# A recommendation tower on one core: the unit of work goes from 256 samples to one tile of 128

## The chip, the cores and the metric

One core of a Trainium2 chip. The metric is the device time of one execution in microseconds (us), as the median of three runs.

## What is computed

Per sample, 39 rows of 64 floats are taken from 39 tables, one row from each; all pairs of the 39 rows are multiplied to dot products (741 numbers); these and 16 dense features go through three layers. 512 samples.

```python
e = jnp.stack([tbl_f[ids[:, f]] for f in range(39)], axis=1)      # (512, 39, 64)
gram = jnp.einsum('bfd,bgd->bfg', e, e)
row, col = jnp.triu_indices(39, k=1)
h = jnp.concatenate([gram[:, row, col], dense_ctx], axis=1)        # (512, 757)
h = jnp.maximum(h @ W_top1 + b_top1, 0.0)                          # 512 wide
h = jnp.maximum(h @ W_top2 + b_top2, 0.0)                          # 256 wide
y = h @ W_top3                                                     # (512, 1)
```

The tables have 125,000, 12,500, 1,250 or 1,000 rows.

## The kernel before

It has two ways to fetch rows. The 18 fields with the largest tables are **gathered**: GpSimd issues one indirect DMA for each field and each tile of 128 samples (line 300), 72 in all, one behind the other; each brings 128 rows of 256 B into `emb`, samples on the partitions. The other 21 fields (`ONE_HOT`, smallest tables first, so twelve of 1,000 rows and nine of 1,250) are **looked up**: SP loads the whole table (`load_table`, a ring of four), VectorE splits it into three bf16 parts and makes a 0/1 matrix by comparing with the ids (`prepare_hot`), which ScalarE places (`place_ids`) and SP loads (`load_ids_lot`); TensorE multiplies the two (`look_up`, line 437: 48 matmuls for 1,000 rows, 60 for 1,250). `take_set` copies the result of four such fields from PSUM to `embT`.

`embT` holds the rows transposed, 64 dimensions by samples, on both partition halves. In this kernel the unit is a **super** of two tiles: tile 0 of a super lies on partitions 0 to 63, tile 1 on 64 to 127. A gathered field of both tiles lies side by side in `emb`, and one transpose of 128 by 128 (`turn`, line 453) puts both where they belong; a turn has three or four fields, there are five turns for a super, and ScalarE copies each out with one instruction (`take_turned`). `turn_ps` is a single buffer, so a turn waits for the copy of the one before.

`gram(u)` then multiplies pairs of samples (64 pairs for each partition half, 6 to a PSUM bank, 11 batches); ScalarE copies the batches of the lower half out, VectorE those of the upper (`take_grams`). A **repack** of six DMAs for each unit of 128 samples puts the upper triangle on the partitions of `zT` (line 232): SP issues those of units 0, 1 and 2, GpSimd that of unit 3. The layers follow for each unit (`layer1`, `layer2`, `layer3`, lines 486, 499, 506).

The order of it all is one list, `STEPS`, which TensorE, VectorE and ScalarE each walk from the front, taking their own part of each step. The first super's turns stand between the look-ups 0 to 15; the second's first turn after look-up 19; then gram 0, two turns, the layers of unit 0 with the last two turns between, gram 1, the layers of units 1, 2 and 3. The weights of layer 1 lie over the 0/1 matrices, so SP loads them after the last look-up (line 279). The small weights and the dense features are loaded behind table 8 (`W2_AFTER`), the dense ones in eight DMAs.

Of the kernel before, what the change touches and what calls it, by code (L numbers as in the profile page):

```python
# [5 lines left out]
DIM = 64  # L6
# [4 lines left out]
SUPERS = TILES // 2  # L11
GW = 2 * FIELDS
PER_BANK = 512 // GW
GRAM_BATCHES = -(-PAIRS // PER_BANK)
# [3 lines left out]
UNITS = 2 * SUPERS  # L18
# [6 lines left out]
GROUP_SIZES = [4, 4, 4, 3, 3]  # L25
# [62 lines left out]
def hots(first, last):  # L88
    return [("hot", s) for s in range(first, last + 1)]


def turns(u, *groups):
# [10 lines left out]
assert sorted(TURNS) == [(u, k) for u in range(SUPERS) for k in range(GROUPS)]  # L103
# [20 lines left out]
def dlrm_kernel(nc, tables, ids, ids_hot, denseT, w1, b1, w2, b2, w3, eye, zeros, out):  # L124
# [5 lines left out]
    with ExitStack() as ctx:  # L130
# [6 lines left out]
        def sem(name):  # L137
# [87 lines left out]
        def repack(eng, v, blocks):  # L225

            u, s = v // 2, v % 2
            for h in range(2):
                eng.wait_ge(gram_out[h], GRAM_BATCHES * (u + 1))
# [336 lines left out]
```

## Time and profile before

| | |
|---|---|
| median of three runs | 150.87 us (150.02 to 153.61) |
| profiled execution | 151.85 us |
| its span, first to last instruction | 150.0 us |
| mean granted TensorE clock | 0.966 |
| TensorE matmul busy | 133.4 us (89%), 1984 records |
| TensorE weight load busy | 122.5 us (82%) |
| VectorE, ScalarE, GpSimd busy | 78.3 (52%), 63.2 (42%), 80.4 us (54%) |
| DMA | 18.45 MB, mean 123 GB/s |

The span is what the trace shows; the profiled execution's time is 1.85 us longer, and 0.98 us above the median. Busy shares are means over three different stretches: look-ups to 79 us, then gram and layers of the first super, then those of the second. The clock is a share of 2.4 GHz.

### The profile page before, as it was taken

How to read it: one execution, taken by the hardware profiler on the slowest of the kernel's cores; microseconds unless marked ns; L12 is line 12 of the kernel's file. 1: busy time of each engine (PE TensorE's matmuls, PEld its weight loads, DVE VectorE, ACT ScalarE, POOL GpSimd, SP SyncE). 2: the span in 40 equal slices, each digit the busy share in tenths (PEclk: the TensorE clock that was granted, in tenths of full speed). 3: DMA queues.
4: the chain of work that ended last, by engine and by line, in shares of the span. 5: the costliest groups of instructions: out<-in, count | busy, mean ns of one | idle time of the engine just before them, and what ended most of it. 6: DMA issues, size and time to landing. Idle time of an engine off the chain costs nothing.

```text
span 150.0 us, 4561 instructions
## 1 busy us (share of the span) xinstructions
PE 133.4 (89%) x1984; PEld 122.5 (82%) x1984; DVE 78.3 (52%) x159; ACT 63.2 (42%) x116; POOL 80.4 (54%) x84
## 2 busy tenths in 40 slices
PE   6769999489999799999997994099979999999994
PEld 2269999479999699999996983099959999799892
DVE  5899999909999999979203652000016630000000
ACT  3587376036458471640044655001356631313312
POOL 1477877778778788787777777774000036000000
PEclk9999999978999999999999999857999999999999
DMA  4996685686569664631116812451000017100000
GB/s 110 314 321 220 180 240 129 160 286 202 200 202 265 184 203 139 184 113 27 26 31 200 342 34 69 102 136 38 4 0 4 0 33 170 41 4 0 0 0 5
DMA packets 12563, 18.45 MB, mean 123 GB/s; under 512 B 3587, under 2 KB 6978, under 8 KB 12415
## 3 DMA queue, kind: packets, MB, share of 16 engines
q1 hardware_dynamic: 9823, 15.08, 31.8%
q0 software_dynamic: 2576, 2.81, 9.0%
q10 hardware_dynamic: 144, 0.26, 0.9%
q8 instruction: 16, 0.26, 0.7%
q14 instruction: 4, 0.03, 0.1%
HBM read 16.36 MB, written 0.00 MB: 109 GB/s over the span
## 4 chain that ended last, share of the span: by engine, by line
PE 58%; POOL 20%; DMA 8%; issue 7%; SPq 3%; ACT 2%; DVE 0%
POOL emb L300 20%; PE wide_ps L486 19%; PE gram_ps L437 18%; PE gram_ps L468 14%; DMA emb<-tbl,idx 4%; DMA idx<-ids 3%; SPq L232 3%; PE head_ps L499 3%; PE wide_ps L499 2%; PE turn_ps L453 1%; DMA zT<-shared 1%; PE head_ps L506 1%; ACT embT L346 1%; ACT h L390 1%; DVE shared L314 0%
## 5 line engine op out<-in xcount | busy, mean ns | idle before, releaser
L300 POOL DMA_INDIRECT emb<-tbl,idx x72 | 76.1, 1057 | 26.1 <-issue 21.6
L437 PE MATMUL gram_ps<-hot_words,shared 125*64 125x256 bf16 x1116 | 64.1, 277 | 2.2 <-DVE shared L332 2.2
L437 PEld LDWEIGHTS gram_ps<-hot_words,shared 125*64 125x64 bf16 x1116 | 61.5, 112 | 4.4 <-DVE hot_words L328 2.8
L328 DVE TENSOR_SCALAR hot_words<-chunk_of 125x1024 bf16<-125x1024 f16 x93 | 34.6, 435 | 0.0
L486 PE MATMUL wide_ps<-zT,hot_words 128*128 128x128 f32 x224 | 29.0, 294 | 5.1 <-DMA zT<-shared 5.1
L486 PEld LDWEIGHTS wide_ps<-zT,hot_words 128*128 128x128 f32 x224 | 28.1, 209 | 5.8 <-issue 5.5
L373 ACT ACTIVATE chunk_of<-shared,first_row 125x512 f16<-125x512 int32 x42 | 27.3, 716 | 10.7 <-DMA shared<-ids_hot 10.7
L468 PE MATMUL gram_ps<-embT 64*78 64x78 f32 x512 | 20.8, 232 | 1.6 <-ACT embT L346 0.7
L468 PEld LDWEIGHTS gram_ps<-embT 64*78 64x78 f32 x512 | 19.3, 146 | 3.3 <-issue 1.2
L314 DVE COPY grams<-gram_ps 78x468 f32<-78x468 f32 (+1 forms) x11 | 6.9, 627 | 23.7 <-PE gram_ps L468 23.6
L322 DVE TENSOR_TENSOR shared<-shared 125x512 f32<-125x512 f32 (+1 forms) x21 | 15.5, 740 | 6.1 <-DMA shared<-tbl 6.1
L383 ACT ACTIVATE h<-wide_ps,b_sb 128x128 f32<-128x128 f32 x16 | 5.9, 368 | 27.7 <-PE wide_ps L486 27.7
L332 DVE TENSOR_TENSOR shared<-shared 125x512 f32<-125x512 f32 (+1 forms) x21 | 15.5, 737 | 0.0
L346 ACT ACTIVATE embT<-gram_ps 128x512 f32<-128x512 f32 (+1 forms) x12 | 6.8, 635 | 19.6 <-PE gram_ps L437 19.6
L232 POOL DMA_DIRECT2D zT<-grams x6 | 3.9, 658 | 19.1 <-DVE grams L314 19.1
L314 DVE COPY shared<-gram_ps 78x468 f32<-78x468 f32 (+1 forms) x11 | 6.9, 627 | 11.8 <-PE gram_ps L468 11.0
L346 ACT ACTIVATE embT<-turn_ps 128x512 f32<-128x512 f32 (+1 forms) x10 | 6.3, 631 | 11.4 <-PE turn_ps L453 11.4
L453 PE MATMUL turn_ps<-ident,emb 128*128 128x128 f32 x36 | 6.0, 284 | 4.2 <-DMA emb<-tbl,idx 3.3
L453 PEld LDWEIGHTS turn_ps<-ident,emb 128*128 128x128 f32 x36 | 3.8, 141 | 6.1 <-issue 4.6
L346 ACT ACTIVATE shared<-gram_ps 78x468 f32<-78x468 f32 (+1 forms) x11 | 6.3, 577 | 4.8 <-PE gram_ps L468 4.1
L346 ACT ACTIVATE grams<-gram_ps 78x468 f32<-78x468 f32 (+1 forms) x11 | 6.4, 577 | 4.5 <-PE gram_ps L468 4.5
L514 PE MATMUL gram_ps<-h 128*128 128x512 bf16 x16 | 5.0, 484 | 1.5 <-DVE h L335 1.5
(19 smaller groups left out, 31.6 us busy)
## 6 DMA issues: line engine op xcount, KB each, us to landing
shared<-ids_hot SPq DMA_DIRECT2D x9, 512.0 KB, 5.5
shared<-tbl SPq DMA_DIRECT2D x12, 224.0 KB
shared<-tbl SPq DMA_DIRECT2D x9, 280.0 KB
hot_words<-w SPq DMA_DIRECT2D x1, 1792.0 KB
emb<-tbl,idx POOLq DMA_INDIRECT x72, 2.5
shared<-ids_hot SPq DMA_DIRECT2D x2, 256.0 KB
w_sb<-w SPq DMA_DIRECT2D x1, 512.0 KB
shared<-tbl SPq DMA_DIRECT2D x12, 26.0 KB
```

Of the source, the lines that this page charges most:

```text
L232: eng.dma_start(zT[at:at + rows, u, 0:n, TILE * s:TILE * (s + 1)], src).then_inc(repacked[v], 16)
L300: pool.indirect_dma_start(out=emb[:, DIM * row:DIM * (row + 1)], out_offset=None, in_=tables[ORDER[f]], in_offset=bass.IndirectOffsetOnAxi ...
L314: copy(grams[u][:, :, at:at + len(pr)], src).then_inc(gram_out[h], 1)
L322: nc.vector.tensor_tensor(parts[:, i, 1, 0:kc, :], parts[:, i, 0, 0:kc, :], upper[:, i, 0, 0:kc, :, 1], ALU.subtract).then_inc(second_made, 1)
L328: ins = nc.vector.tensor_scalar(hot[:, s % AHEAD, k:kc:kc // 2, :], chunk_of[:, s % AHEAD, :, :], float(k), None, ALU.is_equal)
L332: nc.vector.tensor_tensor(parts[:, i, 2, 0:kc, :], parts[:, i, 1, 0:kc, :], upper[:, i, 1, 0:kc, :, 1], ALU.subtract).then_inc(parts_made, 1)
L346: return nc.scalar.activation(dst, src, ACT.Copy)
L373: nc.scalar.activation(chunk_of[:, s % AHEAD, half, :], ids_all[0:TP, n % LOT_RING, s - LOTS[n][0], :], ACT.Identity, bias=first_row[:, ki ...
L437: ins = nc.tensor.matmul(gram_ps[g % 2][DIM * h:DIM * h + DIM, at:at + 256].rearrange("d (u b) -> d u b", u=SUPERS), upper[:, i, a, k, :, ...
L453: ins = nc.tensor.transpose(turn_ps[:, TILE * j:TILE * (j + 1)], emb[:, at:at + 2 * DIM], ident[:, :])
L468: ins = nc.tensor.matmul(gram_bank(q, h)[0:GW, GW * c:GW * (c + 1)], pair, pair, start=True, stop=True)
L486: ins = nc.tensor.matmul(l1_ps(m), w1_sb[:, c, 128 * m:128 * (m + 1)], zT[:, v // 2, c, TILE * (v % 2):TILE * (v % 2 + 1)], start=(c == 0) ...
```

## The change

The unit becomes one tile of 128 samples, from the gathers to the layers, and its two halves of 64 samples lie on the two partition halves.

- 19 fields are gathered (76 gathers), 20 looked up. A tile's gathers are in groups of 8, 8 and 3 fields.
- A transpose now takes two fields of one tile: 128 samples by 2 x 64 dimensions. What comes out has the two fields on the two partition halves, and `take_turned` sorts it: for each of the two fields' halves `e` and each half of the samples `h` one copy of 64 partitions. Turns after the last look-up have `e` = 1 taken by VectorE, the others are all ScalarE's. There are twelve turns with 40 transposes.
- `take_set` is one copy for all four tiles.
- There are four grams of 32 pairs a half, in six batches of 6, 6, 5, 5, 5, 5.
- A repack of a tile is 12 DMAs (six for each of the two samples of a pair), with runs of 64 samples where there were 128. SP issues those of tiles 0, 1 and 2 and half of tile 3's, GpSimd the other half.
- The dense features come in four DMAs.
- `STEPS` is written anew. After the last look-up: turn (2, 0), grams 0 and 1, turns (2, 1) and (2, 2), gram 2, the layers of tiles 0 and 1 with turns of tile 3 behind them, gram 3, the layers of tiles 2 and 3.

```diff
-GROUP_SIZES = [4, 4, 4, 3, 3]
+BATCH_PAIRS = [6, 6, 5, 5, 5, 5]
+GROUP_SIZES = [8, 8, 3]
...
-STEPS = (hots(0, 3) + turns(0, 0) + hots(4, 6) + turns(0, 1) + hots(7, 9) + turns(0, 2) + hots(10, 12) + turns(0, 3)
-         + hots(13, 15) + turns(0, 4) + hots(16, 19) + turns(1, 0) + hots(20, 20)
-         + [("gram", 0)] + turns(1, 1, 2) + [("l1", 0, 0), ("l1", 0, 1), ("l2", 0)] + turns(1, 3) + [("l3", 0)]
-         + turns(1, 4) + [("gram", 1)]
-         + [("l1", 1, 0), ("l1", 1, 1), ("l2", 1), ("l3", 1)]
+STEPS = (hots(0, 5) + turns(0, 0) + hots(6, 8) + turns(0, 1) + hots(9, 10) + turns(0, 2) + hots(11, 13) + turns(1, 0)
+         + hots(14, 16) + turns(1, 1) + hots(17, 17) + turns(1, 2) + hots(18, 19) + turns(2, 0)
+         + [("gram", 0), ("gram", 1)] + turns(2, 1, 2) + [("gram", 2)]
+         + [("l1", 0, 0), ("l1", 0, 1), ("l2", 0), ("l1", 1, 0), ("l3", 0), ("l1", 1, 1), ("l2", 1)]
+         + turns(3, 0, 1) + [("l3", 1)] + turns(3, 2) + [("gram", 3)]
          + [("l1", 2, 0), ("l1", 2, 1), ("l2", 2), ("l1", 3, 0), ("l3", 2), ("l1", 3, 1), ("l2", 3), ("l3", 3)])
...
+def odd_on_dve(t, k):
+    return STEPS.index(("turn", t, k)) > STEPS.index(("hot", HOTS - 1))
...
-            for at, rows, g0, n in blocks:
-                src = grams[u][FIELDS * s:FIELDS * s + rows, FIELDS * s + g0:FIELDS * s + g0 + n, :]
-                eng.dma_start(zT[at:at + rows, u, 0:n, TILE * s:TILE * (s + 1)], src).then_inc(repacked[v], 16)
+            for at, rows, g0, n in BLOCKS:
+                src = grams[t][FIELDS * s:FIELDS * s + rows, FIELDS * s + g0:FIELDS * s + g0 + n, :]
+                eng.dma_start(zT[at:at + rows, t, 0:n, PAIRS * s:PAIRS * (s + 1)], src).then_inc(done, 16)
...
-            repack(sp, 0, BLOCKS)
-            repack(sp, 1, BLOCKS)
-            repack(sp, 2, BLOCKS)
+            for t in range(TILES - 1):
+                repack(sp, t, 0, repacked[t])
+                repack(sp, t, 1, repacked[t])
+            repack(sp, TILES - 1, 0, repacked[TILES - 1])
...
+        def take_turned(copy, eng, t, k, e, done):
+            eng.wait_ge(turned, TURNS.index((t, k)) + 1)
+            n = group_pairs(k)
+            at, count = GROUP_AT[k] + n * e, min(n, GROUP_SIZES[k] - n * e)
+            src = turn_ps[DIM * e:DIM * e + DIM, 0:TILE * count].rearrange("d (f h b) -> d h b f", h=2, b=HALF)
+            for h in range(2):
+                ins = copy(embT_bf[DIM * h:DIM * h + DIM, t, :, at:at + count], src[:, h])
+            ins.then_inc(done, 1)
...
-                for u in range(SUPERS):
-                    ins = copy(embT_bf[:, u, :, at:at + len(fields)], src[:, u])
-                ins.then_inc(set_out, 1)
+                copy(embT[:, :, :].rearrange("p t (b f) -> p (t b) f", f=FIELDS)[:, :, at:at + len(fields)], src)\
+                    .then_inc(set_out, 1)
...
-                for j in range(GROUP_SIZES[k]):
-                    at = DIM * emb_row(u, GROUP_AT[k] + j, 0)
-                    ins = nc.tensor.transpose(turn_ps[:, TILE * j:TILE * (j + 1)], emb[:, at:at + 2 * DIM], ident[:, :])
+                for j in range(group_pairs(k)):
+                    width = DIM * min(2, GROUP_SIZES[k] - 2 * j)
+                    at = DIM * (t * GATHER_FIELDS + GROUP_AT[k] + 2 * j)
+                    ins = nc.tensor.transpose(turn_ps[0:width, TILE * j:TILE * (j + 1)], emb[:, at:at + width], ident[:, :])
```

## Rows read from the trace of the kernel before

**Rows 1.** Chain that ended last, 44 us on: start us, us, what.

```profile
44.60 6.17 DMA emb<-tbl,idx
...
79.10 0.65 ACT embT L346 x2
...
95.45 1.94 DMA zT<-shared
...
121.09 6.45 PE wide_ps L486 x56
...
130.22 6.45 PE wide_ps L486 x56
...
138.51 3.13 PE wide_ps L486 x28
```

**Rows 2.** TensorE's timeline, 5 to 130 us: start us, us, engine, line, operation, count.

```profile
20.03 8.05 PE L437 MATMUL gram_ps<-hot_words,shared 125*64 125x256 bf16 x144
30.56 0.63 PE L453 MATMUL turn_ps<-ident,emb 128*128 128x128 f32 x4 [2.48 <-DMA emb<-tbl,idx]
31.12 9.72 PE L437 MATMUL gram_ps<-hot_words,shared 125*64 125x256 bf16 x144
...
50.91 0.52 PE L453 MATMUL turn_ps<-ident,emb 128*128 128x128 f32 x3 [0.83 <-DMA emb<-tbl,idx]
...
75.59 3.47 PE L437 MATMUL gram_ps<-hot_words,shared 125*64 125x256 bf16 x60
79.80 10.68 PE L468 MATMUL gram_ps<-embT 64*78 64x78 f32 x256 [0.73 <-ACT embT L346]
...
97.53 9.25 PE L486 MATMUL wide_ps<-zT,hot_words 128*128 128x128 f32 x56 [5.06 <-DMA zT<-shared]
```

**Rows 3.** Stretches: us, busy PE, PEld, DVE, ACT, POOL, clock, DMA share, GB/s.

```profile
32.00:34.00 2.00, 2.00 (x22) 1.76 (x20) 0.00 (x0) 1.03 (x2) 1.43 (x2) 0.50 1.03 332
72.00:76.00 4.00, 4.00 (x70) 3.63 (x66) 0.30 (x1) 0.89 (x2) 2.88 (x4) 1.00 0.13 28
98.00:100.00 2.00, 2.00 (x11) 2.00 (x10) 0.00 (x0) 0.00 (x0) 1.39 (x3) 0.50 0.57 160
125.00:127.00 2.00, 2.00 (x20) 2.00 (x20) 0.00 (x0) 0.37 (x1) 1.23 (x3) 1.00 0.83 166
```

**Rows 4.** GpSimd's timeline: the gathers numbered 46, 57 and 72, then repack.

```profile
69.16 1.50 POOL L300 DMA_INDIRECT emb<-tbl,idx  x1 [0.31 <-issue]
...
83.59 0.95 POOL L300 DMA_INDIRECT emb<-tbl,idx  x1 [0.30 <-issue]
...
102.32 0.94 POOL L300 DMA_INDIRECT emb<-tbl,idx  x1 [0.30 <-issue]
122.37 3.86 POOL L232 DMA_DIRECT2D zT<-grams  x6 [19.10 <-DVE grams L314]
```

**Rows 5.** SP's queue, 24 to 130 us.

```profile
25.76 3.03 SPq L276 DMA_DIRECT2D zT<-denseT  x8
...
29.24 1.79 SPq L249 DMA_DIRECT2D shared<-tbl  x4
...
91.09 10.38 SPq L232 DMA_DIRECT2D zT<-shared  x12
121.70 5.51 SPq L232 DMA_DIRECT2D zT<-grams  x6
```

**Rows 6.** VectorE's timeline: the longest wait for a table.

```profile
34.05 0.69 DVE L322 TENSOR_TENSOR shared<-shared 125x512 f32<-125x512 f32 x1 [4.16 <-DMA shared<-tbl]
...
36.66 0.68 DVE L322 TENSOR_TENSOR shared<-shared 125x512 f32<-125x512 f32 x1
```

**Rows 7.** Groups by line, shapes apart: busy us, mean ns, idle before.

```profile
L486 PEld LDWEIGHTS wide_ps<-zT,hot_words 128*128 128x128 f32 x224 | 28.1, 209 | 5.8 <-issue 5.5 <-DMA zT<-grams 0.2
...
L346 ACT ACTIVATE embT<-turn_ps 128x512 f32<-128x512 f32 x6 | 4.1, 675 | 8.8 <-PE turn_ps L453 8.8
...
L346 ACT ACTIVATE embT<-gram_ps 128x128 f32<-128x128 f32 x2 | 0.6, 428 | 2.2 <-PE gram_ps L437 2.2
```

More of the change, by code:

```diff
@@ L10 @@
 PAIRS = TILE // 2
-SUPERS = TILES // 2
+HALF = TILE // 2
 GW = 2 * FIELDS
-PER_BANK = 512 // GW
-GRAM_BATCHES = -(-PAIRS // PER_BANK)
+HALF_PAIRS = PAIRS // 2
+BATCH_PAIRS = [6, 6, 5, 5, 5, 5]
+GRAM_BATCHES = len(BATCH_PAIRS)
+assert sum(BATCH_PAIRS) == HALF_PAIRS and max(BATCH_PAIRS) * GW <= 512
 DENSE = 16
@@ L293, in _ @@
             pool.wait_ge(ids_in, 16)
-            for u in range(SUPERS):
+            for t in range(TILES):
                 for k in range(GROUPS):
-                    for f in range(GROUP_AT[k], GROUP_AT[k] + GROUP_SIZES[k]):
-                        for h in range(2):
-                            at = (2 * u + h) * FIELDS + f
-                            row = emb_row(u, f, h)
-                            pool.indirect_dma_start(
-                                out=emb[:, DIM * row:DIM * (row + 1)], out_offset=None, in_=tables[ORDER[f]],
-                                in_offset=bass.IndirectOffsetOnAxis(ap=idx[:, at:at + 1], axis=0),
-                            ).then_inc(gathered[u][k], 16)
@@ L304, in _ @@
-            pool.wait_ge(zt_cleared, 1)
-            repack(pool, UNITS - 1, BLOCKS)
-        def take_grams(copy, eng, u, h):
+                    for i in range(GROUP_SIZES[k]):
+                        at = t * FIELDS + GROUP_AT[k] + i
+                        row = emb_row(t, k, i)
+                        pool.indirect_dma_start(
+                            out=emb[:, DIM * row:DIM * (row + 1)], out_offset=None, in_=tables[ORDER[GROUP_AT[k] + i]],
+                            in_offset=bass.IndirectOffsetOnAxis(ap=idx[:, at:at + 1], axis=0),
+                        ).then_inc(gathered[t][k], 16)
@@ L339, in _ @@
                     prepare_hot(step[1])
+                elif step[0] == "turn" and odd_on_dve(*step[1:]):
+                    take_turned(nc.vector.tensor_copy, dve, step[1], step[2], 1, turn_out[1])
                 elif step[0] == "gram":
@@ L393, in take_l3 @@
                 act.wait_ge(l3_done, v + 1)
[L394 to L395 removed]
+                copy(y[:, TILE * v:TILE * (v + 1)], y_ps).then_inc(y_out, 1)
             load_ids_lot(act, 0)
@@ L412, in _ @@
                 elif step[0] == "turn":
-                    take_turned(*step[1:])
+                    t, k = step[1:]
+                    take_turned(copy, act, t, k, 0, turn_out[0])
+                    if not odd_on_dve(t, k):
+                        take_turned(copy, act, t, k, 1, turn_out[0])
                 elif step[0] == "gram":
@@ L441, in look_up, with turn @@
                 ins.then_inc(hot_done, 1)
-            def turn(u, k):
-                n = TURNS.index((u, k))
+            def turn(t, k):
+                n = TURNS.index((t, k))
                 if n == 0:
```

108 lines of the change are left out of this document (57 added, 51 removed).

## The prediction

> **What bounds the kernel now.** I read the chain of waits first [rows 1]. Up to about 51 us it runs through the gathers and ends with a landing of 6.17 us, for which TensorE waited; from there on it is TensorE's matmuls, with three breaks: the copy of the last looked-up set (0.65 us), a repack landing (1.94 us) and, last, the layers of two units one behind the other, from 130.22 us on. TensorE's own timeline [rows 2] gives the breaks their price. It waited 2.48 and 0.83 us for gathers, 0.73 us for the set, 5.06 us for the repack of unit 0. Two of these waits cost twice: after the first, the same 144 look-up matmuls took 9.72 us, not 8.05, and after the last, a layer 1 took 9.25 us, where the chain has 9.13 us for layer 1, layer 2 and layer 3 together of a later unit (121.09 to 130.22). The stretches show why [rows 3]: the granted clock was 0.50, TensorE's lower level of 1.2 GHz, at 32 to 34 and at 98 to 100 us. So the bound is TensorE's order of work from the first look-up to the end, some 9 us of waits and 4.5 us of slow clock in it. What comes after a gram depends on who is late: the gathers, at one per 1.25 to 1.4 us on GpSimd [rows 4], or SP's repack queue [rows 5].
>
> I count two stages: A up to the first gram matmul (79.80 us before), B from there to the end (70.2 us before).
>
> **Stage A, part by part.**
> - One field fewer is looked up: its 60 matmuls went from 75.59 to 79.06 us on TensorE, behind them only the last set's copy. Minus 3.47 us [rows 2].
> - The turns stand later against the gathers. A gather is one instruction for 128 rows in both kernels, so gather n of after can be read off gather n of before. The second turn needs 16 gathers, which TensorE had at 30.56 us; now two look-ups more (96 matmuls, 5.4 us) stand ahead of it and it is reached at 28.1 + 5.4 = 33.5 us. The wait of 0.83 us was for gather 30, landed at 44.60 + 6.17 = 50.8 us; near that time now stands turn (1, 0), which needs 27. Minus 2.48, minus 0.83, and the slow clock behind the first of them, 9.72 − 8.05 = minus 1.67 us.
> - What is late next there: VectorE. It waited 4.16 us for the table of look-up 9 [rows 6], while TensorE waited for its turn. SP issued that table, the first of four pieces, at 29.24 us, behind eight issues of the dense part that took 3.03 us (25.76 on) [rows 5]. Four of the eight are gone, so the table comes at about 32.3 us instead of 34.05, and with one preparation of 2.6 us (34.05 to 36.66) behind it look-up 9 can start at about 35.0, where TensorE arrives at 34.1. Plus 1.0 us; the bounds are 0 and 2.6 (the table no earlier than before). After it VectorE and TensorE go at about the same pace, 2.7 us for 48 matmuls (8.05 / 3).
> - Turns: 20 transposes instead of 18 stand ahead of the end of the look-ups, plus four for tile 2 (four took 0.63 us). Plus 0.3 us.
> - ScalarE now takes a turn out in four copies of 64 partitions by 256 (two once VectorE takes the odd ones). No row has this shape: between 0.43 us (128 elements) and 0.675 (512) [rows 7], so about 0.5, some 1.9 us a turn for 0.675 before. ScalarE was busy for 42% of the span; the next turn on TensorE is over 5 us away. Nothing, as long as that distance is there; bounds 0 and 1.2 us for the next place_ids.
> - Look-ups now end at 75.0 − 4.98 + 1.0 + 0.3 = 71.3 us. Turn (2, 0) needs 46 gathers. Gather 46 was issued at 69.16 us and DMA was lightly used in that part (0.13 [rows 3]); the shortest landing is 2.3 to 2.5 us after issue, so 71.7 us: plus 0.4 us, with bounds of 0 and 4 (the landing of 6.17 us). The last set's copy is one of 1,024 elements, estimated from rows 7 at 1.1 us; it runs beside this turn and replaces 0.65 us of copies.
>
> Sum of A: −3.47 − 2.48 − 0.83 − 1.67 + 1.0 + 0.3 + 0.4 = −6.75; the first gram starts at about 73.05 us.
>
> **Stage B.** A gram of one tile is half of the 10.68 us of the gram of two [rows 2]; it has six batches for five and a half, which I put at 0.1 us: 5.4 each.
> - Grams 0 and 1: 10.8.
> - Turns (2, 1) and (2, 2), each behind the copies of the one before: transposes 0.6 + 0.3, two copies one behind the other 0.9 and 0.65, hand-overs 0.5: 3.0. Gather 57 was issued at 83.59 us and lands 2.5 later, at 86.1, or up to 0.9 earlier, since VectorE's work, beside which a gather takes 1.4 us for 1.25, ends sooner; the copy ends at 85.5. Bounds 0 and 0.6 more, taken as 0.
> - Gram 2: 5.4. Layers 1 and 2 of tile 0: 8.3 (130.22 to 138.51). Repack 0 hides: 12 issues, at 10.38 / 12 = 0.865 us each [rows 5], begin 6.0 us after the first gram's start; the last lands 1.94 after its issue, 17.5 us after that start, and TensorE comes at 19.2.
> - Repack 1 ends 24 issues after the same point, 6.0 + 23 × 0.865 + 1.94 = 27.8 us; TensorE comes at 27.5. Wait 0.3.
> - Layers 1 and 2 of tile 1 with layer 3 of tile 0 between: 8.85 (138.51 on, without its end).
> - Turns (3, 0), (3, 1), (3, 2), with two waits for copies: 3.9. All 76 gathers [rows 4] are issued by 102.32 + 4 × 1.25 = 107.3 us and landed by 110, TensorE comes to them at about 110 to 113.
> - Gram 3: 5.4, and the layers of tile 2: 8.3. Under them lies repack 3, six issues on SP and six on GpSimd (3.86 us there). Before, the same twelve after a gram that ended at 121.1 released unit 2 with a short wait of 0.2 us [rows 7] at 130.15: 9.0 us, where the cover is now 8.3. Wait 0.7.
> - The last unit and the store, 138.51 to 150.0: 11.5.
>
> Sum of B: 10.8 + 3.0 + 5.4 + 8.3 + 0.3 + 8.85 + 3.9 + 5.4 + 8.3 + 0.7 + 11.5 = 66.45 us. What left it, against 70.2: the 5.06 us wait, 2.8 us of slow clock (9.25 − 6.45, the latter the row of the chain at 121.09), against some 4 us of added turns and waits. Span 73.05 + 66.45 = 139.5 us, 10.5 less. The profiled execution had a span of 150.0 and a time of 151.85 us, 1.0 above the median of 150.87: 141.3 for such an execution, 140.3 for a median (150.87 − 10.5, rounded down).
>
> **A size of descriptor.** A repack DMA now moves 256 B pieces where it moved 512 B pieces, as many per DMA, and there are twice as many DMAs. At 125 to 127 us, with nothing but repacks in flight, 0.83 of 16 engines moved 166 GB/s, which is 41 ns for one 512 B piece. At 72 to 76 us, with nothing but gathers, 0.13 moved 28 GB/s, which is 19 ns for one 256 B piece [rows 3]. A tile has 1,746 pieces, so 2.1 us of all engines at 19 ns and 4.5 us at 41, under 10.4 us of issue. I take this as hidden.
>
> The Trainium skill (DMA: Bandwidth & Descriptors, Specifications) asks for at least 512 B per transfer and says that below this the engines read, modify and write. By that rule the repacks, not the gathers, would be the dear small pieces. The rows on gathers of 256 B do not show such a surcharge, but these read HBM.
>
> **Rivals.**
> 1. The clock falls in a thin stretch. The two turn blocks of B have 0.9 to 1.5 us of TensorE work in 3.0 and 3.9 us, and a wait of 2.48 us before was followed by the lower clock. For: that row. Against: the waits of 0.83 and 0.73 us at 50 and 79 us were not, and the two blocks are broken into waits of that kind. Price 1.67 to 2.8 us for each: 142 to 145 us. Chance 0.24.
> 2. Feeding. The table comes as late as before (+1.6), gather 46 lands late (+2 or so): 141.5 to 144. Chance 0.13.
> 3. Small pieces cost double, 82 ns. Then a tile takes 8.9 us of engine time, close to SP's pace; where SP and GpSimd issue together (5.5 us) the last repack ends about 3.4 us later, and repack 1 about 1: 144.7 us. The Trainium skill's rule above (DMA: Bandwidth & Descriptors) would act in this way. Chance 0.06.
> 4. Slower than before: SP's queue. 24 issues in a row stand ahead of tile 1's layers, and six more ahead of the last tile's. At a price of x per issue the waits grow by 24 and 6 times (x − 0.865), so from 0.865 + 10.5 / 30 = 1.22 us on the change loses; at 1.3 us it costs 30 × 0.435 = 13 us, 153 us. For: beside GpSimd's the six took 5.51 us, 0.92 each, already more than the twelve that stood alone. Against: 0.865 and 0.92 are far from 1.22, and the descriptors per issue are as many as before. Chance 0.02.
> 5. The change does not do what it says: tile by tile work starts earlier, but nothing of the end moves, as the gathers, four more, hold the last tile. The last is needed at about 113 us and has 3 us to spare, so they would have to end 11 us later: the 30 from gather 46 on at 1.28 + 0.37 = 1.65 us each, where 26 took 33.16 us before; 148 us. Chance 0.03.
>
> **How the numbers follow.** The forecast, 138 to 142 us around 140.3, has 0.52. All but rivals 4 and 5 end below 147.85, which is 2% under the median; 2% is also about what a measurement of this kernel can tell, as its three runs lie between 150.02 and 153.61. The range of 137.5 to 145.0 takes in the bounds of the feed and of gather 46 and rivals 1 to 3, and leaves out some 0.15. The low end is the sum without its waits and added hand-overs (−2.8). Faster 0.94, same 0.03, slower 0.03.
>
> **What would show it.** In the changed profile: no wait for gathers on TensorE before 60 us, a short one for VectorE at look-up 9; first gram at 72 to 74 us; layer 1 of tile 0 starts without a wait and at full clock; 36 repack issues on SP near 0.87 us each; a wait under 1 us ahead of tile 1 and of tile 3. It is wrong if the granted clock falls below 1 after 60 us, if the look-ups end after 74 us, or if a repack wait is over 2 us.

## The result and the profile after

| | before | after |
|---|---|---|
| median | 150.63 us (10 runs, 149.44 to 153.61) | 144.6 us (10 runs, 140.92 to 148.01) |
| ratio | | 0.9423, interval 0.9364 to 0.9482 |
| profiled execution, span | 151.85, 150.0 us | 142.0, 139.9 us |
| granted clock of the profiled execution | 0.966 | 1.0 |

The executions of the changed kernel spread more than those of the kernel before, and the mean granted clock of an execution goes with its time: with the profiled ones there are twelve, six at 1.0 with 140.9 to 143.2 us, one at 0.988 with 144.9, three at 0.976 with 144.4 to 146.2, two at 0.965 with 147.3 and 148.0. The ratio compares only executions within 1.5% of their kernel's fastest, for the changed kernel four, all at full clock; that of the two medians is 0.960.

So there are two results. The path of work is close to the forecast: the span of the profile is 139.9 us, the sum said 139.5. The median is 4.3 us above the forecast of 140.3, inside the range and 0.4 us under its upper end. More than half of that goes with the clock (rival 1), but not all: the six executions at full clock have a median of 142.3 us, 2.0 above the forecast.

The look-ups and turns on TensorE in the changed kernel (line 461 for 437 before, 480 for 453, 497 for 468, 519 for 486), its timeline, answering to [rows 2]:

```profile
33.03 0.66 PE L480 MATMUL turn_ps<-ident,emb 128*128 128x128 f32 x4
35.57 5.46 PE L461 MATMUL gram_ps<-hot_words,shared 125*64 125x256 bf16 x96 [1.88 <-DVE shared L360]
...
72.29 0.66 PE L480 MATMUL turn_ps<-ident,emb 128*128 128x128 f32 x4
73.61 5.77 PE L497 MATMUL gram_ps<-embT 64*78 64x78 f32 x134 [0.67 <-ACT embT L376]
79.85 5.12 PE L497 MATMUL gram_ps<-embT 64*78 64x78 f32 x122 [0.47 <-issue]
...
86.58 0.41 PE L480 MATMUL turn_ps<-ident,emb 128*128 128x128 f32 x2 [1.02 <-ACT embT L376]
87.87 5.38 PE L497 MATMUL gram_ps<-embT 64*78 64x78 f32 x128 [0.88 <-ACT embT L376]
93.18 6.52 PE L519 MATMUL wide_ps<-zT,hot_words 128*128 128x128 f32 x56
...
101.37 3.30 PE L519 MATMUL wide_ps<-zT,hot_words 128*128 128x128 f32 x28
...
111.81 0.63 PE L480 MATMUL turn_ps<-ident,emb 128*128 128x128 f32 x4 [1.01 <-ACT embT L376]
...
113.44 0.41 PE L480 MATMUL turn_ps<-ident,emb 128*128 128x128 f32 x2 [0.48 <-ACT embT L376]
114.73 5.34 PE L497 MATMUL gram_ps<-embT 64*78 64x78 f32 x128 [0.88 <-ACT embT L376]
120.00 6.52 PE L519 MATMUL wide_ps<-zT,hot_words 128*128 128x128 f32 x56
```

The wait of 2.48 us for gathers ahead of the second turn (33.03) is gone, and a wait of 1.88 us for VectorE at look-up 9 (35.57) stands in its place; the 96 matmuls behind it took 5.46 us, full clock in this execution. The first gram starts at 73.61. Layer 1 of tile 0 (93.18) follows gram 2 without a wait, and so do those of tiles 1 (101.37) and 2 (120.00). What is left behind the look-ups are waits for copies, 1.02 and 0.88, then 1.01, 0.48 and 0.88 us, and a break of 0.47 us at the start of gram 1 (after 134 of 256 matmuls) that the profile puts down to nothing.

SP's queue, answering to [rows 5], and VectorE's longest wait, answering to [rows 6]:

```profile
24.75 1.40 SPq L293 DMA_DIRECT2D zT<-denseT  x4
...
26.59 2.62 SPq L269 DMA_DIRECT2D shared<-tbl  x4
...
79.68 20.41 SPq L252 DMA_DIRECT2D zT<-shared  x24
100.19 25.31 SPq L252 DMA_DIRECT2D zT<-grams  x18
```

```profile
32.73 0.69 DVE L350 TENSOR_TENSOR shared<-shared 125x512 f32<-125x512 f32 x1 [3.17 <-DMA shared<-tbl]
```

The dense part takes 1.40 us for 3.03, the table of look-up 9 is issued at 26.59 for 29.24 and lands at 32.73 for 34.05: a gain of 2.65 us at the issue and 1.3 at the landing (taken as the time at which VectorE starts on it). 24 repack issues took 20.41 us, 0.85 each.

### The profile page after: what moved, and what is told of

Its sections match the earlier page's. It is cut to its first block, busy times and chain, and to the rows that moved or that the text cites. A ratio compares the mean times of both kernels' runs of the same rounds, so it can differ in the third digit from the quotient of the medians.

```text
span 139.9 us, 4502 instructions
## 1 busy us (share of the span) xinstructions
PE 127.3 (91%) x1928; PEld 116.5 (83%) x1928; DVE 80.0 (57%) x166; ACT 69.7 (50%) x135; POOL 83.5 (60%) x88
## 4 chain that ended last, share of the span: by engine, by line
PE 78%; DMA 7%; ACT 4%; SPq 4%; DVE 4%; issue 2%
PE gram_ps L461 35%; PE wide_ps L519 18%; PE gram_ps L497 15%; DMA shared<-tbl 7%; ACT embT L376 4%; PE turn_ps L480 3%; PE head_ps L532 3%; PE wide_ps L532 3%; DVE hot_words L356 2%; SPq L269 1%; PE head_ps L539 1%; SPq L293 1%; DVE shared L360 1%; DVE shared L350 1%; SPq L288 0%
## 5 line engine op out<-in xcount | busy, mean ns | idle before, releaser
L461 PE MATMUL gram_ps<-hot_words,shared 125*64 125x256 bf16 x1056 | 59.4, 273 | 3.7 <-DVE shared L360 3.7
L461 PEld LDWEIGHTS gram_ps<-hot_words,shared 125*64 125x64 bf16 x1056 | 56.8, 110 | 6.0 <-DVE hot_words L356 4.5
L376 ACT ACTIVATE embT<-turn_ps 64x256 f32<-64x256 f32 (+2 forms) x36 | 13.7, 382 | 11.6 <-PE turn_ps L480 11.1
L332 DVE COPY embT<-turn_ps 64x256 f32<-64x256 f32 (+1 forms) x12 | 4.7, 388 | 25.6 <-PE turn_ps L480 25.5
L376 ACT ACTIVATE embT<-gram_ps 128x1024 f32<-128x1024 f32 x5 | 6.0, 1192 | 8.6 <-PE gram_ps L461 8.5
L342 DVE COPY grams<-gram_ps 78x390 f32<-78x390 f32 (+1 forms) x12 | 7.0, 587 | 5.3 <-PE gram_ps L497 3.7
L342 DVE COPY shared<-gram_ps 78x390 f32<-78x390 f32 (+1 forms) x12 | 7.0, 587 | 4.7 <-PE gram_ps L497 4.4
L376 ACT ACTIVATE grams<-gram_ps 78x390 f32<-78x390 f32 (+1 forms) x12 | 6.5, 545 | 5.7 <-PE gram_ps L497 4.2
L480 PE MATMUL turn_ps<-ident,emb 128*128 128x128 f32 (+1 forms) x40 | 6.9, 286 | 2.5 <-ACT embT L376 2.5
L376 ACT ACTIVATE shared<-gram_ps 78x390 f32<-78x390 f32 (+1 forms) x12 | 6.5, 544 | 4.7 <-PE gram_ps L497 4.4
```

Source lines behind the costliest of these rows:

```text
L342: copy(grams[t][:, :, at:at + len(pr)], src).then_inc(gram_out[h], 1)
L376: return nc.scalar.activation(dst, src, ACT.Copy)
L461: ins = nc.tensor.matmul(gram_ps[g % 2][DIM * h:DIM * h + DIM, at:at + 256].rearrange("d (t b) -> d t b", t=TILES), upper[:, i, a, k, :, 1 ...
L480: ins = nc.tensor.transpose(turn_ps[0:width, TILE * j:TILE * (j + 1)], emb[:, at:at + width], ident[:, :])
```

## The experiments

Twelve kernels ran. "Clock" is the mean granted clock of an execution; a "fall" is a stretch at the lower level. One behind a turn block lowers the mean by about 0.012: where a profile shows one (e1) it is 0.988, where it shows two (e3) 0.976. Behind long waits it lasts longer (0.966 for the two of the kernel before), so the mean alone does not give the number of falls.

**Where the clock falls.** The first four look for the place. The filler is this, `fills` being a count per step:

```diff
             for step in STEPS:
+                for _ in range(fills.get(step, 0)):
+                    nc.tensor.matmul(wide_ps[0][:, 256:384], eye_bf[:, 0:128], eye_bf[:, 128:256], start=True, stop=True)
                 if step[0] == "hot":
```

*e1_fill9*: `fills = {("hot", 9): 26}`.

> The changed kernel with 26 small idle matmuls (128 columns, bf16, into unused PSUM columns, read by nobody) on TensorE ahead of look-up 9, where it waited 1.88 us for VectorE. The question is where the granted clock falls in those executions of the changed kernel that took 143 to 148 us (mean clock 0.965 to 0.988), while those with a clock of 1.0 took 140.9 to 142.6. Theory A, the wait at look-up 9 lets the clock fall, as the wait of 2.48 us did in the kernel before: with the filler no execution has a clock under 1 and the median goes from 144.6 to 141.5 us. Theory B, the turn blocks after 84 and 110 us do it (rival 1 of the prediction): the filler here changes nothing, half of the executions stay at 0.965 to 0.988, median 143.5 to 145.5.

Measured: median 143.66 us (6 runs, 142.79 to 144.53), ratio 0.9544 (0.9472 to 0.9617). One of six executions had a clock of 1.0, three had 0.988, two 0.976. Theory A has failed as the only cause: with no wait of that length at look-up 9 the clock still fell, and the profiled execution shows where, at gram 2:

```profile
86.68 0.41 PE L480 MATMUL turn_ps<-ident,emb 128*128 128x128 f32 x2 [1.02 <-DVE embT L332]
87.94 6.60 PE L497 MATMUL gram_ps<-embT 64*78 64x78 f32 x128 [0.85 <-ACT embT L376]
```

The waits are those of the changed kernel, 1.02 and 0.85 us for 1.02 and 0.88, and gram 2 took 6.60 us for 5.38.

*e2_fill_turns*: `fills = {("gram", 0): 8, ("gram", 1): 5, ("turn", 2, 2): 14, ("gram", 2): 12, ("turn", 3, 1): 14, ("turn", 3, 2): 6, ("gram", 3): 12}`.

> The changed kernel with 5 to 14 such idle matmuls ahead of each wait behind the look-ups (grams 0, 1, 2, 3 and turns (2,2), (3,1), (3,2)), 71 in all, at about 56 ns each about as long as the waits that they fill. Theory B (turn blocks): the clock is 1.0 in all executions, median 141 to 142. Theory A (look-up 9): unchanged, median 143.5 to 145.5 with clocks of 0.965 to 0.988 in half of them. If both places do it, the median lies between, at about 143.

Measured: median 142.94 us (142.43 to 145.01), ratio 0.9477 (0.9397 to 0.9557). Four of six had a clock of 1.0, two 0.988, where theory B had all six at 1.0; where those two fell is not known. Against one of six in e1, the clock seems to answer to the fillers in the turn blocks more than to the one at look-up 9; the median hardly does (0.7 us, inside the intervals).

This profile holds a second lesson. Its order of work up to look-up 9 is that of the changed kernel, and yet TensorE waited 1.00 us there, not 1.88, because the table came sooner:

```profile
31.98 0.69 DVE L350 TENSOR_TENSOR shared<-shared 125x512 f32<-125x512 f32 x1 [2.29 <-DMA shared<-tbl]
```

In the five profiles whose steps are the same up to there the wait is 1.00 (e2), 1.22 (e4), 1.77 (e6), 1.88 and 2.19 us (e7): it varies by over a microsecond from one execution to the next.

e2's timeline ahead of tile 1's layers shows how little slack the repack has:

```profile
101.88 3.39 PE L519 MATMUL wide_ps<-zT,hot_words 128*128 128x128 f32 x28 [0.31 <-DMA zT<-shared]
```

*e3_late_small*: the small loads behind the last table.

```diff
-W2_AFTER = 8
+W2_AFTER = HOTS - 1
```

> The changed kernel with the small loads (weights of layer 2 and 3, biases, dense features) behind the last table instead of behind table 8, so that SP does not issue them ahead of table 9. The prediction's step: table 9 is late because SP is busy with those issues for some 4 us. If so, VectorE's wait of 3.17 us for it and TensorE's 1.88 us at look-up 9 go, the first gram starts at 71.5 to 72 us instead of 73.6, the span is 137.9 to 138.3, and by theory A the clock stays at 1.0 as well: median 139.5 to 140.5. By theory B the median is 142 to 143.5 with low clocks in half of the executions. Rival: table 9 is late because the DMA engines are full with tables and ids (share 0.8 to 1.0 there); then the wait shrinks by 1 us at most.

Measured: median 143.55 us (142.88 to 144.47), ratio 0.9524 (0.9453 to 0.9596); no execution at 1.0. TensorE's timeline of e3_late_small:

```profile
34.24 5.43 PE L461 MATMUL gram_ps<-hot_words,shared 125*64 125x256 bf16 x96
...
73.05 0.63 PE L480 MATMUL turn_ps<-ident,emb 128*128 128x128 f32 x4 [2.16 <-DMA emb<-tbl,idx]
73.61 5.77 PE L497 MATMUL gram_ps<-embT 64*78 64x78 f32 x134
...
86.36 0.41 PE L480 MATMUL turn_ps<-ident,emb 128*128 128x128 f32 x2 [1.02 <-DVE embT L332]
87.62 6.61 PE L497 MATMUL gram_ps<-embT 64*78 64x78 f32 x128 [0.85 <-ACT embT L376]
...
115.88 6.73 PE L497 MATMUL gram_ps<-embT 64*78 64x78 f32 x128 [0.84 <-ACT embT L376]
```

The first half of the expectation holds: no wait at look-up 9 (34.24). The second does not. The look-ups end at 70.9 us and TensorE waits 2.16 us for gather 46, issued at 69.92; the first gram starts at 73.61, to the hundredth where it did with the wait. So in the changed kernel the look-ups ran level with the gathers at that point, and what the table's wait cost is not to be had without moving turn (2, 0). The rows also show both falls: 6.61 us for gram 2 and 6.73 for gram 3 behind the turn blocks, where the changed kernel has 5.38 and 5.34. The stretches of the two kernels say the same (columns as in [rows 3]):

```profile
85.00:87.00 2.00, 0.75 (x6) 0.27 (x3) 1.41 (x4) 1.35 (x4) 1.70 (x2) 1.00 0.24 44
...
89.00:91.00 2.00, 2.00 (x35) 2.00 (x34) 1.01 (x2) 0.81 (x2) 1.55 (x2) 0.50 0.33 65
...
116.00:118.00 2.00, 2.00 (x35) 2.00 (x36) 0.39 (x1) 0.46 (x1) 0.00 (x0) 0.53 0.00 0
```

```profile
85.00:87.00 2.00, 0.97 (x6) 0.49 (x6) 1.42 (x3) 1.35 (x3) 1.60 (x2) 1.00 0.22 44
...
89.00:91.00 2.00, 2.00 (x54) 1.86 (x51) 1.52 (x3) 1.36 (x3) 1.70 (x2) 1.00 0.29 68
...
116.00:118.00 2.00, 2.00 (x54) 1.86 (x51) 1.53 (x3) 1.36 (x3) 0.00 (x0) 1.00 0.00 0
```

0.50 and 0.53 in the one, 1.00 in the other, behind turn blocks of nearly the same length (2.94 and 2.96 us for the first).

*e5_late_and_fill*: both edits, e3's and e2's.

> The small loads behind the last table and the idle matmuls in the waits behind the look-ups, both. Each theory of the clock gives 1.0 in all executions here; span 137.9 to 138.5, median 139.5 to 140.5. If some executions are still at a lower clock, it falls at a third place, and its rows show where.

Measured: median 142.68 us (141.89 to 145.85), ratio 0.9456 (0.9388 to 0.9525). Four of six at 1.0, one at 0.988, one at 0.976. The profiled one, at 0.988, fell at the third place, the wait for gather 46:

```profile
73.35 1.05 PE L480 MATMUL turn_ps<-ident,emb 128*128 128x128 f32 x4 [2.76 <-DMA emb<-tbl,idx]
...
75.18 6.13 PE L497 MATMUL gram_ps<-embT 64*78 64x78 f32 x128
```

2.76 us of waiting, and the gram behind it took 6.13 us. So taking one wait away can bring another place up. It need not: e3 waited 2.16 us at the same place, and its gram took no longer than the changed kernel's.

**What the turn copies and SP's issues are worth.**

*e4_act_turns*:

```diff
 def odd_on_dve(t, k):
-    return STEPS.index(("turn", t, k)) > STEPS.index(("hot", HOTS - 1))
+    return False
```

> The changed kernel with all turn copies on ScalarE, as before the last look-up, none on VectorE. Each copy of a turn behind the look-ups takes two copies more (0.84 us for 64 by 256, about 0.6 for one field). On the path lie four such copies of (2,1), (2,2), (3,0), (3,1), (3,2), that is 3 x 0.84 + 2 x 0.6 = 3.7 us, and the turn blocks get longer and emptier. If nothing else happens: span 143.6 at full clock, and theory B says that the clock falls in every execution at one or both blocks, each 1.2 to 1.4 us: median 146.5 to 149. If the waits for copies were covered by gathers or repacks anyway: median below 145.5.

Measured: median 150.51 us (10 runs, 146.25 to 152.29), ratio 0.9748 (0.967 to 0.9827). The profiled execution has a span of 146.1 us with two falls (clock 0.977):

```profile
87.11 0.44 PE L480 MATMUL turn_ps<-ident,emb 128*128 128x128 f32 x2 [1.78 <-ACT embT L376]
88.94 6.89 PE L497 MATMUL gram_ps<-embT 64*78 64x78 f32 x128 [1.38 <-issue]
...
119.41 6.86 PE L497 MATMUL gram_ps<-embT 64*78 64x78 f32 x128 [1.38 <-issue]
```

Waits of 1.78 and 1.38 us for 1.02 and 0.88 (the profile puts only the first down to a copy), and both grams slow: 6.89 and 6.86 us. Without the 3.0 us of the falls the span is 143.1, 3.2 over the changed kernel's; its first gram started 0.6 us sooner, so the path term is 3.8 us, 3.7 expected. Of it 3.4 us lie in the two turn blocks, the rest in grams 0 and 1. The median lies 8.5 us above the changed kernel's execution at full clock (142.0), and path and two falls make 6.2 of it. The clocks of the ten are 0.943 to 0.988, seven of them below the profiled one's, so in most executions the clock was low for longer; whether in more places or longer in one, no profile shows. The lower end of the theory held, its upper end (149) was too low.

*e7_double_issue*: SP issues `repack`'s 12 DMAs of tile 0 again into a scratch tile, ahead of tile 1's. Nothing reads that tile.

> The changed kernel in which SP issues the 12 repack DMAs of tile 0 a second time, into a tile that nothing reads, ahead of those of tile 1. It measures the price of an SP issue and how much slack the repack of tile 1 has (the prediction: a wait of 0.3 us already; the profile of the changed kernel: no wait). If issues are the bound (0.85 us each) and there is no slack: layer 1 of tile 1 waits 9.5 to 10.5 us, the clock falls in it (plus 2 to 3 us), the span is 151 to 153, slower than the kernel before: the mechanism of rival 4. If the DMA engines have room and issues overlap, or SP has several us to spare: span under 146.

Measured: median 155.95 us (4 runs, 153.9 to 158.33), ratio 1.0303 (1.0201 to 1.0406): slower than the kernel before. Its queue and its timeline:

```profile
92.60 10.01 SPq L307 DMA_DIRECT2D scratch<-shared  x12
102.72 9.64 SPq L254 DMA_DIRECT2D zT<-shared  x12
```

```profile
36.18 7.10 PE L469 MATMUL gram_ps<-hot_words,shared 125*64 125x256 bf16 x96 [2.19 <-DVE shared L368]
...
113.48 6.08 PE L527 MATMUL wide_ps<-zT,hot_words 128*128 128x128 f32 x28 [9.52 <-DMA zT<-shared]
```

12 issues took 10.01 us, and TensorE waited 9.52 us for the repack of tile 1: issue time goes to the path one to one, with half a microsecond of slack. The layer behind took 6.08 us for 3.30. So rival 4's mechanism is real, and only its price per issue (0.85, not 1.22) kept it away. This execution also fell at look-up 9, where it waited 2.19 us (7.10 us for 96 matmuls), and in gram 3 (6.86 us for 5.34); with these its span of 156.4 us is above the 151 to 153 expected.

**Undoing parts.**

*e10_dense_eight*: the changed kernel with the dense features in eight DMAs, `for h in range(2)` over halves of 64 samples, as before.

> The changed kernel with the dense features in eight DMAs, as before, not four. The prediction has table 9 late by SP's issues ahead of it: four more are 1.5 us. Expected by that: TensorE's wait at look-up 9 is 3.0 to 3.6 us instead of 1.88, the clock falls behind it as in the kernel before and in its variant with later turns (9.72 us for 144 matmuls instead of 8.05), first gram at 75.0 to 77 us instead of 73.6, median 146 to 148. If the landing is bound by full DMA engines instead, the wait stays at 1.5 to 2.3 us and nothing changes: median 143 to 145.

Measured: median 144.82 us (4 runs, 142.86 to 146.92), ratio 0.9611 (0.9491 to 0.973).

```profile
36.64 7.10 PE L462 MATMUL gram_ps<-hot_words,shared 125*64 125x256 bf16 x96 [2.69 <-DVE shared L361]
...
76.22 5.77 PE L498 MATMUL gram_ps<-embT 64*78 64x78 f32 x134 [0.67 <-ACT embT L377]
```

The profile has the wait at 2.69 us, less than the 3.0 expected, 7.10 us behind it, and the first gram 2.6 us later. That bears the mechanism out only in part: SP issued the table at 28.55 us for 26.59, but VectorE had it at 33.79, where with four dense DMAs it had it at 31.98 (e2) to 33.51 (e1). The median is below the 146 to 148 expected and does not differ from the changed kernel's 144.6: four runs can't part them.

*e6_18_gathered*: `GROUP_SIZES = [8, 8, 2]`, look-up 20 behind 19.

> The changed kernel with 18 fields gathered and 21 looked up, as before the change (a tile's third group has two fields). It prices the swap of one field alone: the 21st look-up is 60 matmuls, 3.4 us, and stands on the path behind look-up 19. Prediction's term (3.47 us on the path, nothing given back by four gathers fewer): first gram at 76.7 to 77.4 us, span 3.0 to 3.5 us longer than the changed kernel's at like clock, 142.5 to 143.5 at full clock, median 145.5 to 148. Rival (the gathers bind what follows, so fewer of them give part of it back): span under 142 at full clock.

Measured: median 146.05 us (4 runs, 144.9 to 150.43), ratio 0.9756 (0.9627 to 0.9886). First gram at 76.18 us, 2.57 later, not 3.1 or more: the last turn began 3.08 us later, but the last set now has one field, and gram 0 no longer waits 0.67 us for its copy. The profiled span is 143.2 with one fall (gram 2 took 6.82 us for 5.38), 141.8 without it: below 142, as the rival had it, though not by its reason, since TensorE waited for no gather here. The median is inside the 145.5 to 148 expected.

*b1_before_late_turns*: the kernel before with its first super's turns later.

```diff
-STEPS = (hots(0, 3) + turns(0, 0) + hots(4, 6) + turns(0, 1) + hots(7, 9) + turns(0, 2) + hots(10, 12) + turns(0, 3)
-         + hots(13, 15) + turns(0, 4) + ...
+STEPS = (hots(0, 3) + turns(0, 0) + hots(4, 8) + turns(0, 1) + hots(9, 11) + turns(0, 2) + hots(12, 14) + turns(0, 3)
+         + hots(15, 15) + turns(0, 4) + ...
```

> The kernel BEFORE with only the order of the first super's turns moved: the second turn behind look-up 8 instead of 6, the third behind 11, the fourth behind 14 instead of 12. It tests the terms of stage A alone: the waits of 2.48 and 0.83 us for gathers and the 1.67 us of slow clock should go, and a wait for VectorE at look-up 9 of 2 to 2.6 us should come, since the eight dense issues stay ahead of table 9. Prediction's theory (the clock fell for the wait for gathers): first gram at 77.0 to 77.8 us instead of 79.80, median 148 to 149 against 150.6. Rival (any wait of such a length lets the clock fall, so the one at look-up 9 does it too): first gram at 78.5 to 79.3, median 149.5 to 150.5.

Measured: median 152.58 us (4 runs, 151.66 to 153.73), ratio 1.015 (1.0064 to 1.0237).

```profile
37.57 9.72 PE L437 MATMUL gram_ps<-hot_words,shared 125*64 125x256 bf16 x144 [2.65 <-DVE shared L332]
...
80.12 10.51 PE L468 MATMUL gram_ps<-embT 64*78 64x78 f32 x256 [0.74 <-ACT embT L346]
```

The rival was right and did not go far enough. 2.65 us of waiting for VectorE, then 9.72 us for the 144 matmuls, the figure of the kernel before to the hundredth, and a first gram at 80.12 for 79.80. The wait changed its name and kept its price. The median is above both theories' ranges.

*b2_before_late_both*: b1's order and `W2_AFTER = HOTS - 1`.

> The kernel BEFORE with both: the first super's turns later, and the small loads behind the last table. The first alone gave nothing, since the wait at look-up 9 took the place of the wait for gathers. If that wait is all that was in the way: no wait at look-up 9, no low clock before 90 us, first gram at 74.5 to 75.8 us instead of 79.8, and the wait for the repack of unit 0 and its slow clock as before, so median 146 to 147.5 against 150.8. It then tells how much of the change's gain needs neither tiles of 128 nor another split of the fields. If gathers bind it (turn (1,0) needs 44): first gram at 76 to 78, median 148 to 149.5.

Measured: median 148.62 us (10 runs, 146.28 to 151.12), ratio 0.9858 (0.9784 to 0.9932). No wait and no low clock at look-up 9, first gram at 77.83 us. My order had put turn (0, 4) too early in it, which waited 3.24 us for gather 36; that is the part missing from 75, and the rival in the expectation (gathers bind it) is what came:

```profile
59.37 0.52 PE L453 MATMUL turn_ps<-ident,emb 128*128 128x128 f32 x3 [3.24 <-DMA emb<-tbl,idx]
59.81 13.29 PE L437 MATMUL gram_ps<-hot_words,shared 125*64 125x256 bf16 x240
```

Behind this wait, the longest at any turn in these profiles, the clock did not fall: the 240 matmuls took 13.29 us, as they did in the kernel before, and the granted clock is 1.00 in every stretch from 50 to 66 us. A long wait does not bring the lower clock each time.

The two edits gave 2.4 us of median over the 151.0 of the kernel before as it ran beside them (ratio 0.9858), with units of 256 samples and the old split of the fields. So part of the changed kernel's gain needs neither.

**A version that beats both.** *e8_spread* moves the turns of tiles 2 and 3 between other work, and has e3's edit as well:

```diff
-         + hots(14, 16) + turns(1, 1) + hots(17, 17) + turns(1, 2) + hots(18, 19) + turns(2, 0)
-         + [("gram", 0), ("gram", 1)] + turns(2, 1, 2) + [("gram", 2)]
-         + [("l1", 0, 0), ("l1", 0, 1), ("l2", 0), ("l1", 1, 0), ("l3", 0), ("l1", 1, 1), ("l2", 1)]
-         + turns(3, 0, 1) + [("l3", 1)] + turns(3, 2) + [("gram", 3)]
+         + hots(14, 16) + turns(1, 1) + hots(17, 17) + turns(1, 2) + hots(18, 19)
+         + [("gram", 0)] + turns(2, 0) + [("gram", 1)] + turns(2, 1, 2) + [("gram", 2)]
+         + [("l1", 0, 0), ("l1", 0, 1), ("l2", 0)] + turns(3, 0) + [("l1", 1, 0), ("l3", 0), ("l1", 1, 1)]
+         + turns(3, 1) + [("l2", 1)] + turns(3, 2) + [("l3", 1), ("gram", 3)]
...
-W2_AFTER = 8
+W2_AFTER = HOTS - 1
```

> The changed kernel with the small loads behind the last table, and turns spread out: turn (2,0) between grams 0 and 1, turn (3,0) behind layer 2 of tile 0, turn (3,1) behind layer 1 of tile 1, turn (3,2) behind its layer 2. Then the look-ups' early end is not given back to gather 46, the waits for copies in front of gram 3 (about 2.4 us) are covered by layers, and only the block (2,1), (2,2) is left, which is bound by gather 57, landing at 85.5 to 86. Expected: first gram at 71.7 to 72.3 us, gram 2 at 87 to 87.5, gram 3 ending 2 to 2.5 us earlier than 120.1, span 137 to 138 at full clock; clock under 1 in at most half of the executions, median 139.5 to 141.5. Rival (the order matters little because the gathers or SP's repacks bind tile 3): span 139.5 or more.

Measured: median 139.47 us (6 runs, 138.37 to 141.37), ratio 0.9223 (0.9156 to 0.9291), below the changed kernel's interval. Clocks 1.0 twice, 0.988 or 0.987 three times, 0.975 once: four of six below 1, where at most half had been expected. The two at full clock took 138.4 and 138.7 us, the changed kernel's six 140.9 to 143.2.

```profile
72.38 5.38 PE L497 MATMUL gram_ps<-embT 64*78 64x78 f32 x128 [1.25 <-ACT embT L376]
...
78.27 5.37 PE L497 MATMUL gram_ps<-embT 64*78 64x78 f32 x128
...
86.20 0.41 PE L480 MATMUL turn_ps<-ident,emb 128*128 128x128 f32 x2 [1.97 <-DMA emb<-tbl,idx]
87.49 6.60 PE L497 MATMUL gram_ps<-embT 64*78 64x78 f32 x128 [0.88 <-ACT embT L376]
...
113.05 5.34 PE L497 MATMUL gram_ps<-embT 64*78 64x78 f32 x128 [0.20 <-ACT embT L376]
118.33 6.52 PE L519 MATMUL wide_ps<-zT,hot_words 128*128 128x128 f32 x56
```

Gram 3 starts at 113.05 with a wait of 0.20 us, for 114.73 with 0.88; grams 0 and 1 are closed up; the one thin block left waits 1.97 us for gather 57, and the fall is there (6.60 us). The span of 138.2 is 0.2 over what I had put for full clock, with a fall of 1.2 in it.

*e9_spread_fill*: e8 with `fills = {("gram", 0): 14, ("turn", 2, 2): 14, ("gram", 2): 12, ("gram", 3): 6}`.

> The spread version (late small loads, turns between other work), which has a median of 139.5 us with clocks of 0.975 to 1.0, plus 46 idle matmuls in the waits that are left: ahead of gram 0, turn (2,2), gram 2 and gram 3. If the thin block (2,1), (2,2) is what lets the clock fall there, the clock is 1.0 in all executions, the span 136.5 to 137.3, median 138.3 to 139.0. If executions with 0.988 remain, the fillers are too short for that block (turn (2,2) waits 1.97 us for gather 57) or it falls elsewhere: median 139 to 140.

Measured: median 139.06 us (6 runs, 138.37 to 140.05), ratio 0.9308 (0.9254 to 0.9362), on another chip than e8; the clock was 1.0 in all six. The timeline of its block (14 more fillers stand ahead of the first row):

```profile
85.40 0.41 PE L480 MATMUL turn_ps<-ident,emb 128*128 128x128 f32 x2 [1.12 <-DMA emb<-tbl,idx]
85.64 0.83 PE L552 MATMUL wide_ps<-ident 128*128 128x128 bf16 x12
86.65 5.34 PE L497 MATMUL gram_ps<-embT 64*78 64x78 f32 x128 [0.18 <-ACT embT L376]
```

The fillers keep the clock: idle matmuls in 1.8 of the 3.8 us between grams, and gram 2 at 5.34 us. e8's and e9's medians and ratios can't be told apart; what e9 shows is the clock and a narrower spread.

## Why the prediction was right, and where it was not

- *The bound is TensorE's order of work.* Right: the sum 139.5 us against a span of 139.9. That it is so close is in part luck. Stage A came 0.6 us late, grams 0 and 1 and the second turn block took 0.6 and 0.5 us more; the waits of 0.3 and 0.7 for repacks did not come.
- *From span to median.* The step that was mis-sized. The median was put 0.8 us above the span, since the kernel before had been profiled 1.0 above its median; here the profiled execution took 2.1 us more than its span and lies 2.6 below the median. Of the 4.3 us between forecast and median, 0.4 are the span's, 1.3 this step's, and 2.6 lie between the profiled execution at full clock and the median. The range held, narrowly: three of the ten executions are above its end of 145.0.
- *Stage A, 73.05 us.* 73.61 measured, and two terms were off that cancel in part. The wait at look-up 9 was put at 1.0 and measured 1.88 (1.00 to 2.19 in the five profiles with the same steps up to there, so the term was inside what one execution or another shows): SP issued the table at 26.6, but it took 6.1 us to land where it had taken 4.8, with a DMA share of 1.00 and 0.99 at 28 to 32 and 32 to 36 us, and look-ups began 0.3 us sooner. The wait for gather 46 was put at 0.4 and was none, because the look-ups came later; e3 shows that the two lie one behind the other and only the later counts. "A wait for gathers goes, and a small wait for VectorE comes" was right by its size and wrong by its reading: I took the 1.67 us of slow clock as bound to the gathers and struck it out. b1, e7 and e10 show it behind waits for VectorE at look-up 9 too (2.65, 2.19, 2.69); the changed kernel's own 1.88 us passed in the profiled execution, and so did b2's 3.24 us for a gather. Turns moved alone gain nothing (b1). That the four dense issues less are what keeps the wait short enough is likely by e10, and not shown.
- *One field fewer looked up, 3.47 us.* Nearly: 2.57 at the first gram (e6). Most of the remainder is the last set's copy, which grows from one field's to four fields': 1.2 us, of which 0.67 stood on the path and which I had taken as hidden by the turn.
- *Grams 5.4 us each.* 11.36 us for the first two, from start to end (73.61 to 84.97), 0.56 over; of it 0.47 is the break that the profile puts down to nothing. Then 5.38 and 5.34.
- *Turn blocks 3.0 and 3.9.* 2.9 (84.97 to 87.87) and 4.4 (110.37 to 114.73), from the end of the work before to the gram. A copy of 64 by 256 took 0.42 us, not 0.5; the second block has three hand-overs between engines, and I had allowed for two.
- *Repacks hide, waits of 0.3 and 0.7.* None. The prediction's 36 issues on SP were a slip: by its own change they are 42 (three tiles of 12, and six). And the slack is small: e2 waited 0.31 us ahead of tile 1, and e7's 12 issues of 10.01 us came out as a wait of 9.52.
- *Pieces of 256 B cost no more.* Right. At 123 to 125 us, SP and GpSimd issuing repacks in both kernels:

```profile
123.00:125.00 2.00, 2.00 (x20) 2.00 (x19) 0.00 (x0) 0.69 (x2) 2.00 (x4) 1.00 0.66 177
```

```profile
123.00:125.00 2.00, 2.00 (x20) 2.00 (x19) 0.00 (x0) 0.37 (x1) 2.00 (x4) 1.00 0.55 138
```

  0.66 of the engines for 177 GB/s in pieces of 512 B is 31 ns each, 0.55 for 138 GB/s in pieces of 256 B is 16 ns. (The same 512 B piece came to 41 ns at 125 to 127 us in the prediction, so the figure is rough.) Half the piece, half the time: the rule of the Trainium skill (DMA: Bandwidth & Descriptors, Specifications), that transfers under 512 B are read, modified and written, did not show as a price between two places in SBUF, and rival 3 did not come.
- *Rival 1, the clock, 0.24.* Here the prediction erred by its chances: six of twelve executions had a clock under 1. Its forecast of 142 to 145 us holds the median, its price does not hold: a fall behind a turn block was put at 1.67 to 2.8 us and cost 1.2 to 1.5 (e1, e3, e4, e6, e8); the executions next to the median (144.4 and 144.9 us) have a clock of 0.976, that of two falls. The step that failed is the argument against it, that waits of 0.7 to 0.8 us had not been followed by a fall: those stood alone in full work, while the blocks have two and three of them within 3 to 5 us. I had the work in the blocks (0.9 to 1.5 us in 3.0 and 3.9) in hand and weighed single waits instead. The place at look-up 9 was missing from the rival altogether. The prediction called itself wrong if the clock fell below 1 after 60 us: in the profiled execution it did not, in e1's and e3's, with the same turn blocks, it did, and where the changed kernel's other executions fell, no profile shows.
- *Rivals 2, 4, 5.* The table did come later than put (0.4 us), and gather 46 is where the path and the gathers meet (e3). The queue (4) is real at 0.85 us an issue, and was not in reach. The last gather was issued at 106.3 us, and TensorE waited for none behind the look-ups, so 5 did not come.

That fillers in the turn blocks keep executions at full clock is shown: on one chip, in one session, 8 of 12 with them (e2, e5) against 1 of 12 without (e1, e3), and with the turns spread 6 of 6 (e9) against 2 of 6 (e8), on two chips. The changed kernel's own 6 of 12 would not be parted from e2's 4 of 6. How much of the changed kernel's median is due to each of the three places is not: I have no profile of one of its own executions at 0.965, and medians of kernels that ran on different chips differ by a microsecond. Of the 10.1 us that the span lost, stage A has 6.2 and stage B 3.9 (66.3 us for 70.2); e6 prices the one field, but no run takes the 5.06 us wait for the repack and its slow clock apart from the rest of stage B, so that smaller units removed them is read from the two profiles alone. The break at gram 1 (0.47 us, 0.81 and 1.01 in e7 and e10, none in e1 and e6) stays unexplained.

## What to carry to other kernels

- When a wait is taken off the path, look for who was second: behind the 2.48 us for gathers stood 2.65 us for VectorE (b1), and gather 46 stood level with TensorE behind that (e3). Price a wait with the clock that may fall behind it, whatever the wait is for, and as a chance: it fell behind 2.48, 2.65, 2.69, 2.19 and 2.76 us, and not behind 3.24 (b2) or 2.16 (e3).
- Small turns with a copy behind each belong between long stretches of other TensorE work, one at a time. Bunched they cost their waits and leave the clock to chance; spread out, as e8 has them ahead of gram 3, 0.20 us of waiting is left.
- Before splitting a repack into more and smaller DMAs, count the issues in the one queue: here 0.85 us each, on the path one to one once the slack is used, while the engines behind had room (0.3 busy).

## What the runs showed of the hardware

- The clock falls or not behind the same pattern of work: e1 and the changed kernel have the same block (waits of 1.02 and 0.85 to 0.88 us, the same transposes), and gram 2 took 6.60 us in the one and 5.38 in the other. At two levels only, 0.50 and 1.00 in stretches that hold no change.
- Idle matmuls whose result nobody reads, put into the waits, kept the granted clock at 1.0 in six of six executions (e9) and in eight of twelve (e2, e5), and where they end before the wait does they cost nothing: e2's first turn block took 2.95 us (84.92 to 87.87), the changed kernel's 2.96.
- A wait of 3.24 us on TensorE left the granted clock at 1.00 (b2, 50 to 66 us); one of 2.19 us was followed by 0.50 (e7, 38 to 40 us).
- The table of look-up 9 was issued 2.65 us sooner and landed 1.3 us sooner, with the DMA engines full in between (share 1.0). That the one is the cause of the other was not tried.
- A repack issue on SP costs the same 0.85 us with pieces of 256 B as the 0.865 us with pieces of 512 B: it does not go by the bytes. It is not one price for every DMA either: the dense ones took 0.35 us each (1.40 for four). The pieces of a repack DMA are as many before as after, so what it goes by stays open.
